# A token tower: fillers on TensorE, fewer waits, and output columns divided 272 and 240

## The diff under test

Four things. Fillers: small empty products of 256 columns are put before the projection, behind the sum of squares, behind the turn of `x1`, and around the first turn of `x2`; the sum of squares is made 128 columns wide instead of one. Waits: TensorE's waits for a high part go where it also waits for the low part. Columns: the down weights, accumulators, gather, copies and stores are divided at column 272 instead of 256. Left gather: 16 single blocks instead of eight pairs, placed behind four different pieces of the right half's first three down units, and stored four blocks at a time.

```diff
+    OUT_COLS = [down_left.shape[3], down_right.shape[3]]
+    OUT_EDGE = [0, OUT_COLS[0], D]
+    RAW_COLS = max(UNIT, CHUNKS * max(OUT_COLS))
...
-        acc = [ps_acc[:, 0:HW], ps_x[:, 0:HW]]
-
-        GATHERS = [(0, j, 2) for j in range(0, TB, 2)] + [(1, 0, 1), (1, 1, 1)] + [
+        acc = [ps_acc[:, 0:OUT_COLS[0]], ps_x[:, 0:OUT_COLS[1]]]
+
+        GATHERS = [(0, j, 1) for j in range(TB)] + [(1, 0, 1), (1, 1, 1)] + [
             (1, j, 2) for j in range(2, TB - 2, 2)] + [(1, TB - 2, 1), (1, TB - 1, 1)]
...
+        LEFT_AT = {(0, 3): range(6), (1, 3): range(6, 8), (2, 1): range(8, 12), (2, 3): range(12, LEFT)}
+
+        STORES = [[0, 1, 2, 3], [4, 5, 6, 7], [8, 9, 10, 11], [12, 13, 14, 15],
+                  [16], [17], [18], [19], [20, 21], [22, 23], [24, 25]]
...
-            def keep_busy(products, bank):
+            def keep_busy(products, bank, n_cols=BANK):
                 for _ in range(products):
-                    pe.matmul(bank[:, 0:BANK], zeros[:].to_broadcast([P, P]), zeros[:].to_broadcast([P, BANK]),
+                    pe.matmul(bank[:, 0:n_cols], zeros[:].to_broadcast([P, P]), zeros[:].to_broadcast([P, n_cols]),
                               start=True, stop=True)
...
             keep_busy(1, ps_acc)
+            keep_busy(3, ps_acc, HW)
...
             for c in range(DC):
-                ins = pe.matmul(sumsq, embT_sq[:, c], ones[:], start=(c == 0), stop=(c == DC - 1))
+                ins = pe.matmul(sumsq_wide, embT_sq[:, c], ones[:].to_broadcast([P, P]), start=(c == 0),
+                                stop=(c == DC - 1))
             ins.then_inc(sumsq_done, 1)
+            keep_busy(3, ps_gu[:, 2], HW)
             for n in range(2):
                 pe.wait_ge(x1_ready, n + 1)
                 turn(ps_t[:, n], x1[:, half_cols[n]], x1_turned, 2)
+            keep_busy(2, ps_gu[:, 2], HW)
...
             keep_busy(1, ps_gu[:, 3])
+            keep_busy(1, ps_gu[:, 3], HW)
...
             turn_x2(0)
+            keep_busy(3, ps_gu[:, 3], HW)
...
-                pe.wait_ge(hi_done, DC * u + c + 1)
+
                 pe.wait_ge(lo_done, lo_count(u, c))
...
-                if u == GATES + PAIRS:
-                    for i in range(GATHER_BANKS):
-                        gather(i)
-                if u == GATES + PAIRS + 1:
-                    for i in range(GATHER_BANKS, LEFT):
+                    for i in LEFT_AT.get((u - GATES - PAIRS, k), ()):
                         gather(i)
...
+    LEFT_COLS = D // 2 + P // 8
```

More of the change, by code:

```diff
@@ L34, with tower_program @@
 WARM_UP = 6
-def tower_program(nc, ids, embT, cols, rows, projT, wqkvT, woT, gate_up, down, out):
+def tower_program(nc, ids, embT, cols, rows, projT, wqkvT, woT, gate_up, down_left, down_right, out):
     T = out.shape[0]
@@ L53, in tower_program @@
     RAW, SPLIT = 4, 3
-    WIDE = DC * 2 * (HALF + EXPERTS)
+    OUT_COLS = [down_left.shape[3], down_right.shape[3]]
+    OUT_EDGE = [0, OUT_COLS[0], D]
+    RAW_COLS = max(UNIT, CHUNKS * max(OUT_COLS))
+    GATE_COLS = DC * 2 * (HALF + EXPERTS)
+    WIDE = max(GATE_COLS, CHUNKS * max(OUT_COLS))
     SCALE = float(D) ** -0.5
     assert embT.shape[2] == P and T % P == 0 and HALF * SPP == CHUNKS * P and D == BANK and T == DC * BANK
-    assert UNIT == CHUNKS * HW and len(PIECES) == DC
+    assert sum(OUT_COLS) == D and len(PIECES) == DC
     NW, BQKV, GW = 0, DC, DC + 3 * DC
@@ L68, in sem @@
             return ctx.enter_context(nc.semaphore(name))
-        raw = sb("raw", [P, RAW, UNIT])
+        raw = sb("raw", [P, RAW, RAW_COLS])
         slot_hi = sb("slot_hi", [P, SPLIT, WIDE], F32R)
@@ L99, in gate_part @@
         def gate_part(slot, u):
-            return slot[:, u % SPLIT, :].rearrange("p (c g n) -> p c g n", c=DC, g=2)
+            return slot[:, u % SPLIT, 0:GATE_COLS].rearrange("p (c g n) -> p c g n", c=DC, g=2)
         def down_raw(u, k):
             a, b = PIECES[k]
-            return raw[:, u % RAW, a * HW:b * HW]
+            n = OUT_COLS[(u - GATES) // PAIRS]
+            return raw[:, u % RAW, a * n:b * n]
         def down_part(slot, u, k):
             a, b = PIECES[k]
-            return slot[:, u % SPLIT, a * HW:b * HW]
-        staged = [raw[:, 2 * n:2 * n + 2, :].rearrange("p s n -> p (s n)")[:, 0:TB * HW].rearrange(
+            n = OUT_COLS[(u - GATES) // PAIRS]
+            return slot[:, u % SPLIT, a * n:b * n]
+        staged = [raw[:, 2 * n:2 * n + 2, :].rearrange("p s n -> p (s n)")[:, 0:TB * OUT_COLS[n]].rearrange(
             "p (j d) -> p j d", j=TB) for n in range(2)]
+        out_cols = [slice(OUT_EDGE[n], OUT_EDGE[n + 1]) for n in range(2)]
         cols_sb = sb("cols_sb", [P, cols.shape[1]])
@@ L117, in tower_program @@
         ids_sb = sb("ids_sb", [TB, P], I32)
-        ids_f = sb("ids_f", [TB, 2, P])
         ids_b = sb("ids_b", [P, P], BF16)
@@ L138, in tower_program @@
         h2 = sb("h2", [P, D])
+        ids_f = h2[0:TB, 0:2 * P].rearrange("t (a p) -> t a p", a=2)
         x2T_hi, x2T_lo = x1T_hi, x1T_lo
@@ L165, in tower_program @@
         ps_h = [ps_x[:, 0:HW], ps_acc[:, 0:HW]]
-        sumsq, scores = ps_gu[:, 3, 0:1], ps_t[:, 1, 0:P]
+        sumsq_wide, sumsq, scores = ps_gu[:, 3, 0:P], ps_gu[:, 3, 0:1], ps_t[:, 1, 0:P]
         weight_sum, attn_sum = ps_t[:, 1, P:P + 1], ps_gu[:, 2, 0:1]
@@ L171, in tower_program @@
         half_cols = [slice(0, HW), slice(HW, D)]
-        acc = [ps_acc[:, 0:HW], ps_x[:, 0:HW]]
-        GATHERS = [(0, j, 2) for j in range(0, TB, 2)] + [(1, 0, 1), (1, 1, 1)] + [
+        acc = [ps_acc[:, 0:OUT_COLS[0]], ps_x[:, 0:OUT_COLS[1]]]
+        GATHERS = [(0, j, 1) for j in range(TB)] + [(1, 0, 1), (1, 1, 1)] + [
             (1, j, 2) for j in range(2, TB - 2, 2)] + [(1, TB - 2, 1), (1, TB - 1, 1)]
         LEFT = sum(n == 0 for n, _, _ in GATHERS)
-        STORES = [[0, 1], [2, 3], [4, 5], [6, 7], [8], [9], [10], [11], [12, 13], [14, 15], [16, 17]]
+        LEFT_AT = {(0, 3): range(6), (1, 3): range(6, 8), (2, 1): range(8, 12), (2, 3): range(12, LEFT)}
+        STORES = [[0, 1, 2, 3], [4, 5, 6, 7], [8, 9, 10, 11], [12, 13, 14, 15],
+                  [16], [17], [18], [19], [20, 21], [22, 23], [24, 25]]
         assert TB == 16
@@ L235, in copy_out @@
             n, j, blocks = GATHERS[i]
-            src = gather_bank[i % GATHER_BANKS][:, 0:blocks * HW].rearrange("p (j d) -> p j d", j=blocks)
+            src = gather_bank[i % GATHER_BANKS][:, 0:blocks * OUT_COLS[n]].rearrange("p (j d) -> p j d", j=blocks)
             eng.wait_ge(gathered, i + 1)
@@ L259, in _ @@
             units = [gate_up.rearrange("e h p c g n -> (e h) p (c g n)")[u] for u in range(GATES)] + [
-                down[n, pair] for n in range(2) for pair in range(PAIRS)]
+                half[pair].rearrange("p c d -> p (c d)") for half in (down_left, down_right) for pair in range(PAIRS)]
             for u in range(UNITS):
@@ L274, in _ @@
                     sp.wait_ge(lo_done, lo_count(u - RAW, DC - 1))
-                sp.dma_start(raw[:, u % RAW, :], units[u]).then_inc(raw_in[u % RAW], 16)
+                n_cols = UNIT if u < GATES else CHUNKS * OUT_COLS[(u - GATES) // PAIRS]
+                sp.dma_start(raw[:, u % RAW, 0:n_cols], units[u]).then_inc(raw_in[u % RAW], 16)
             out_rows = out.rearrange("(p j) d -> p j d", j=TB)
@@ L285, in _ @@
                 b = GATHERS[loads[-1]][1] + GATHERS[loads[-1]][2]
-                sp.dma_start(out_rows[:, a:b, half_cols[n]], staged[n][:, a:b, :]).then_inc(stored, 16)
+                sp.dma_start(out_rows[:, a:b, out_cols[n]], staged[n][:, a:b, :]).then_inc(stored, 16)
             sp.wait_ge(stored, 16 * len(STORES))
@@ L422, in _ @@
                     act.wait_ge(unit_done, GATES + PAIRS)
-                    act.activation(row_hi[:, half_cols[0]], acc[0], ACT.Copy).then_inc(row_hi_ready, 1)
+                    act.activation(row_hi[:, out_cols[0]], acc[0], ACT.Copy).then_inc(row_hi_ready, 1)
                 for k in range(DC):
@@ L428, in _ @@
             act.wait_ge(unit_done, UNITS)
-            act.activation(row_hi[:, half_cols[1]], acc[1], ACT.Copy).then_inc(row_hi_ready, 1)
+            act.activation(row_hi[:, out_cols[1]], acc[1], ACT.Copy).then_inc(row_hi_ready, 1)
             for i in range(LEFT, len(GATHERS), 2):
@@ L455, in split_lo_two @@
                 dve.tensor_tensor(
-                    slot_lo[:, u % SPLIT, :].rearrange("p (c n) -> p c n", n=HALF + EXPERTS)[:, 2 * k:2 * k + 4, 0:HALF],
+                    slot_lo[:, u % SPLIT, 0:GATE_COLS].rearrange("p (c n) -> p c n", n=HALF + EXPERTS)[:, 2 * k:2 * k + 4, 0:HALF],
                     raw[:, u % RAW, two].rearrange("p (c n) -> p c n", n=HALF),
-                    slot_hi[:, u % SPLIT, :].rearrange("p (c n) -> p c n", n=HALF + EXPERTS)[
+                    slot_hi[:, u % SPLIT, 0:GATE_COLS].rearrange("p (c n) -> p c n", n=HALF + EXPERTS)[
                         :, 2 * k:2 * k + 4, 0:HALF].bitcast(F32),
@@ L666, in _ @@
                     dve.wait_ge(row_hi_ready, 1)
```

(22 more changed lines are left out.)

## What the kernel has to compute

```python
h = rms_norm(rms_norm(emb_table[ids]) @ proj.T)
h = h + attention(layernorm(h))         # one head, q k v, softmax, w_out
x = layernorm(h)
routing = softmax(x @ gate_w.T + gate_b) + expert_bias
comb = top-2 of routing, zero elsewhere
for e in range(8):
    g, u = split(x @ w_gate_up[e].T)    # 704 each
    out += (silu(g) * u) @ w_down[e].T * comb[:, e]
return h + out                          # 2048 x 512
```

## The kernel as it stood

| | |
|---|---|
| time, median of 3 (lowest to highest) | 148.56 us (148.16 to 149.09) |
| the profiled execution: time, span | 149.22 us, 147.7 us |
| granted TensorE clock, mean | 0.983 of full |
| busy: PE, PE weight load, DVE, ACT | 137.4, 128.2, 121.1, 101.8 us |
| DMA | 44.77 MB, 302 GB/s over the span; written 4.19 MB |
| chain that ended last | PE 77%, ACT 8%, DMA 5%, issue 4%, DVE 2% |

### One profiled run, no edit

The page is one execution under the profiler, slowest core; times in us unless marked ns, Lnnn a source line. Parts: engine busy times, 40 slices in busy tenths (PEclk is TensorE's granted clock), DMA queues, the critical chain, the costliest instruction groups (busy, mean ns, idle before and its releaser), DMA issues.

```text
span 147.7 us, 2580 instructions
## 1 busy us (share of the span) xinstructions
PE 137.4 (93%) x901; PEld 128.2 (87%) x901; DVE 121.1 (82%) x183; ACT 101.8 (69%) x173; POOL 3.4 (2%) x14
## 2 busy tenths in 40 slices
PE   7989999989997999999999999999999999999730
PEld 2876786859997999999999999999999999999730
DVE  2969975979979999999999999999999999600440
ACT  3239726569999987897989888969784989100520
POOL 2000400010000000000000000000000000000000
PEclk9997799999999999999999999999999999999997
DMA  4999999994298988899999999989989930592277
GB/s 101 403 424 340 400 424 432 439 397 174 52 371 332 342 308 342 284 374 366 314 388 368 323 412 351 320 308 334 381 317 331 405 128 0 171 327 74 72 255 245
DMA packets 9068, 44.77 MB, mean 303 GB/s; under 512 B 848, under 2 KB 4960, under 8 KB 5472
## 3 DMA queue, kind: packets, MB, share of 16 engines
q1 hardware_dynamic: 8912, 44.58, 80.4%
q10 hardware_dynamic: 144, 0.02, 0.1%
HBM read 40.41 MB, written 4.19 MB: 302 GB/s over the span
## 4 chain that ended last, share of the span: by engine, by line
PE 77%; ACT 8%; DMA 5%; issue 4%; DVE 2%; SPq 1%; DVEq 0%; ACTq 0%
PE ps_gu L828 34%; PE ps_x L863 11%; PE ps_acc L863 11%; PE ps_gu L733 7%; DMA raw<-wqkvT 5%; ACT slot_hi L325 4%; PE ps_gu L878 4%; PE ps_t L839 3%; PE ps_t L878 1%; PE ps_acc L751 1%; ACT interT_hi L347 1%; DVE slot_lo L455 1%; PE ps_gu L751 1%; PE ps_t L684 1%; PE ps_t L763 1%
## 5 line engine op out<-in xcount | busy, mean ns | idle before, releaser
L325 ACT ACTIVATE slot_hi<-raw 128x704 fp32r<-128x704 f32 x64 | 46.7, 786 | 0.6 <-DMA raw<-gate_up 0.6
L455 DVE TENSOR_TENSOR slot_lo<-raw,slot_hi 128x1408 fp32r<-128x1408 f32 x26 | 41.0, 1619 | 0.0
L828 PE MATMUL ps_gu<-slot_hi,x1T_hi 128*128 128x352 f32 x120 | 39.8, 332 | 0.9 <-DVE slot_lo L455 0.8
L828 PE MATMUL ps_gu<-slot_lo,x1T_hi 128*128 128x352 f32 x120 | 38.8, 323 | 0.0
L828 PE MATMUL ps_gu<-slot_hi,x1T_lo 128*128 128x352 f32 x120 | 38.8, 323 | 0.0
L327 ACT ACTIVATE slot_hi<-raw 128x768 fp32r<-128x768 f32 (+1 forms) x32 | 23.0, 783 | 4.9 <-DMA raw<-down 3.4
L446 DVE TENSOR_TENSOR slot_lo<-raw,slot_hi 128x768 fp32r<-128x768 f32 (+1 forms) x32 | 26.0, 886 | 0.0
L828 PEld LDWEIGHTS ps_gu<-slot_hi,x1T_hi 128*128 128x128 f32 x120 | 22.5, 188 | 1.4 <-issue 1.3
L828 PEld LDWEIGHTS ps_gu<-slot_lo,x1T_hi 128*128 128x128 f32 x120 | 22.6, 188 | 0.0
L828 PEld LDWEIGHTS ps_gu<-slot_hi,x1T_lo 128*128 128x128 f32 x120 | 22.5, 188 | 0.0
L333 ACT ACTIVATE qkv<-ps_gu,stat 128x352 f32<-128x352 f32 x16 | 8.9, 553 | 5.6 <-PE ps_gu L828 5.6
(11 more groups left out here) (177 smaller groups left out, 210.5 us busy)
## 6 DMA issues: line engine op xcount, KB each, us to landing
raw<-gate_up SPq DMA_DIRECT2D x16, 1408.0 KB, 8.0
raw<-down SPq DMA_DIRECT2D x8, 1408.0 KB, 8.5
raw<-wqkvT SPq DMA_DIRECT2D x3, 1024.0 KB, 9.2
out<-raw SPq DMA_DIRECT2D x6, 512.0 KB, 4.6
raw<-projT SPq DMA_DIRECT2D x2, 512.0 KB, 4.5
wo<-woT SPq DMA_DIRECT2D x1, 1024.0 KB, 14.1
out<-raw SPq DMA_DIRECT2D x3, 256.0 KB, 3.5
rows_sb<-rows SPq DMA_DIRECT2D x1, 264.0 KB, 12.1
```

Source lines behind the costliest of these rows:

```text
L325: act.activation(gate_part(slot_hi, u)[:, k, :, 0:HALF], gate_raw(u, k), ACT.Copy).then_inc(hi_done, 1)
L455: dve.tensor_tensor(slot_lo[:, u % SPLIT, :].rearrange("p (c n) -> p c n", n=HALF + EXPERTS)[:, 2 * k:2 * k + 4, 0:HALF], raw[:, u % RAW, ...
L828: ins = pe.matmul(ps_gu[:, 2 * (u % 2) + g, 0:HALF], x[:, c], w[:, c, g, 0:HALF], start=(c == 0 and n == 0), stop=(c == DC - 1 and n == 2))
```

## Expected

TensorE was taken to bound the kernel from the first gate/up units to the last down product. 148.56 less 1.0 (clock), plus 0.15 (fillers' cost), less 0.3 (end) gave 147.4 us, range 146.6 to 148.6.

## Measured

The kernel now needs 1.0% less time.

The changed kernel takes 147.03 us (median of 6 runs, 146.47 to 147.32) against 148.75 us before (6 runs, 148.13 to 149.32): a ratio of 0.9899, 95% interval 0.9865 to 0.9933. The forecast was 147.4 us, range 146.6 to 148.6.

What follows compares the result with a forecast made beforehand.

Steps and rivals of the forecast that it cites:

- Fillers restore the clock and bring 1.0 us: First qkv projection, about 13 to 16 us: fillers lift the granted clock from 0.50, taking 1.0 us off the sum.
- forecast bound of 1.07: Turn of the first projection: waiting for ScalarE's scaled copy, it can move forward by 1.07 us at most.
- The taken-out waits give nothing: Down products: they follow one another every 0.120 us without a gap, so leaving out waits gains nothing.
- The narrower right half gives 0.3 us at the end: Store tail: the right half stores 6% less of 2.1 MB and copies are shorter, together 0.3 us.
- 272 and 240 cancel in the down units: Down products: 272 columns add 1.0 us to the left half, and 240 take the same off the right.
- The strongest way to the other side: Right half's 164 products: 240 columns at plain float32 rate would add about 57 us, for 205 us; slower given 0.09.
- Single left blocks stay covered: Left gather: single blocks stay covered by the right half's products; no time was put on them.

## Review

### Why the prediction came close, and which of its steps failed

The time, 147.03 us against 148.75 before, lies 0.4 us under the forecast 147.4 and inside its range; the path to it was mostly another one, and that the total came so close is in part luck: 1.0 us that the fillers alone did not bring stood in the sum in the place of 0.56 us from the waits, which it put at nothing. The main cause of the measured outcome is the pair of parts that act on the end: leaving out the covered waits (alone 147.61 against 148.27 us, ratio 0.9962, interval 0.9929 to 0.9995) and dividing the columns 272 and 240 (with 256 and 256 instead, the changed kernel's ratio is 0.9948, interval 0.9922 to 0.9973, and not 0.9899). Multiplied, the two parts give 0.991 (0.9962 x 0.9899 / 0.9948). The change without any filler already stands at a ratio of 0.9922, the whole change at 0.9899.

- **"Fillers restore the clock and bring 1.0 us": this step failed.** The granted clock was 0.50 from 13 to 16 us in the one profiled execution of before, and the forecast took that as the state of every run. The size that it gave the dip was right: the kernel with only the waits left out has the same code up to the gate/up units, ran there at a clock of 1.00, and started its gate/up products at 30.89 instead of 31.98 us, 1.09 us earlier against a forecast bound of 1.07. But it is a difference between two executions of the same code, one that needs no new filler. (Three microseconds at 0.50 are 1.5 us lost, and the forecast said 1.6; its sum didn't use that figure.) With the fillers alone the kernel took 149.03 against 148.72 us. What a steady clock gives there can be lost again: with the fillers alone, ScalarE then waited for the first gate/up weights, 14.4 us after their issue, and the end took 11.5 us instead of 11.0.

  In the changed kernel the fillers may still help: without them the median is 147.66 us, and six of ten runs took 147.6 to 148.1; with them it is 147.03, and none of six took over 147.32. The mean clocks point the same way. Before's dip alone takes 0.0115 off the mean (1.7 us lost, with clocks of 0.95, three times 0.50, and 0.85 in the five windows from 12 to 17 us, of a span of 147.7). Of the 30 runs of the three kernels with the fillers and without the old waits (the changed one, with 256 columns, with 120 waits put elsewhere) none has a mean under 0.990, so none had such a dip; of the ten without fillers four have 0.985 to 0.988. But a mean also holds time behind the last product, and the intervals, 0.9886 to 0.9957 without and 0.9865 to 0.9933 with the fillers, overlap. So the fillers' share, some 0.3 to 0.6 us by ratios and medians, is likely and not shown.
- **"The taken-out waits give nothing": this step failed.** It looked for gaps between products, and there are none: 0.120 us from one to the next before. The waits acted elsewhere. Before, and with the fillers alone, a 16 KB instruction load falls into the last store stage, the stores pause for some 0.7 us (before: three slices of 54, 11 and 43 GB/s among 340), and from the last high copy to the end it takes 11.0 and 11.5 us. With the waits alone left out there is no load and no pause in that stage, and it takes 10.2 us with the same stores. The gain in time is shown by that kernel's eleven runs; the end stage rests on one profile of each kernel. That the load causes the pause is inferred: the store issue beside it took 1.44 us before and 0.84 with the fillers alone, against 0.38 and 0.37 for the same issues with the waits left out. The waits' own length there is 0.05 us. Whether the length of TensorE's instruction stream places the load is not settled: with 120 waits put back far from the end the end stage stayed at 9.6 us, but there a load came 1.6 us behind the end of the span. What places it, and in how many executions of before it falls among the stores, stays open; before's fastest runs (147.3 us) suggest that it isn't all of them.
- **"The narrower right half gives 0.3 us at the end": the mechanism was right, the term was too small.** From the last high copy to the end it takes 10.2 us with 256 columns, in two kernels, and 9.6 to 9.7 with 240, in three: 0.5 us. Copies, gathers and 6% fewer bytes follow one another there, and all of them shrink.
- **"272 and 240 cancel in the down units": right.** 105 left products took 13.14 instead of 12.59 us, 33 right ones 3.70 instead of 3.96, and from the first gate/up products to the last high copy it took 104.65 us before, 104.63 in the changed kernel, and 104.65 with 256 and 256.
- **The strongest way to the other side, float32r under 256 columns at the rate of plain float32, didn't come.** 33 products of 240 columns in 3.70 us are 0.112 us each, on the line of 0.125 us for 272 and 0.120 for 256.
- **"Single left blocks stay covered": right.** They alone gave a ratio of 1.0036, no gain.

The Trainium skill's page "Runtime: NRT & Kernel Launch", section "Instruction fetch mechanics", says that each engine's instructions are refilled in blocks of 16 KiB while it runs, and that crossing a block's border is mostly hidden. The traces here agree for the gate/up stage, where 16 KB loads come and the units still take 3.87 us; among the stores of before the load stands beside a pause of 0.7 us.

### What to carry to other kernels

A dip of the granted clock in one profile is a property of that execution until several runs show it; look at the times and mean clocks of all runs before putting its whole cost into a sum. The mean needs care: with the fillers alone the profiled execution's mean was 0.989, yet its clock was 1.00 up to 144.3 us and its last product ended at 141.1, so all that it lacked lay behind the last product, where it costs nothing. A semaphore wait that is covered by another costs nothing between products, but it is an instruction: look for instruction loads, which here stood beside the pause, in the stretches where the queue of stores sets the end. Where the last half of the output ends the kernel, move columns to the half whose gather and stores are covered: the products cancel, and the end becomes shorter.

### What the runs showed of the hardware

- The same code met the clock differently: 0.50 from 13 to 16 us in one execution of before, and 1.00 throughout the same stretch in two other kernels without new fillers. The Trainium skill's page "TensorE: Matmul & The Clock Gate", section "What's actually happening", says that the same kernel meets a different number of slow products from run to run; the runs agree.
- Store issues on the sync engine are not of one length. In before they took 0.345 us at the least, 0.424 in the median and 2.447 at the most; in the changed kernel the longest took 0.527. The longest of before, at 127.5 us, lies among the left half's stores and not in the last stage. In the seven profiles used, the three longest issues (2.45 and 1.44 us before, 1.74 with the waits alone left out) each began 0.2 to 0.3 us behind the start of a 16 KB instruction load; without a load beside it the longest took 1.14. The lines are the tile view of the output: least, median and longest in ns, then the first and last start in us.

```profile
L286 SPq DMA_DIRECT2D out<-raw x11: 345/424/2447, 126.3 to 142.7; - x11
```

```profile
L296 SPq DMA_DIRECT2D out<-raw x11: 345/390/527, 125.1 to 140.8; - x11
```

- Float32r products cost nearly the same per column at 240, 256, 272 and 352 columns: 0.112, 0.120, 0.125 and 0.161 us from one to the next.
